# Attention kernel, one core: values padded to 128 weight columns, six probability buffers in place of nine

## The chip, the cores and the metric

The kernel runs on one core of one Trainium2 chip. The metric is the device time of the whole program in microseconds (us). TensorE (PE, its weight loads PEld) multiplies, VectorE (DVE), ScalarE (ACT) and GpSimd (POOL) do elementwise work, SyncE (SP) starts DMAs. Each engine takes its instructions in order; they wait for each other by semaphores.

## The reference, cut to what matters

The input is 2 sequences of 1024 tokens with 128 features. A half feed-forward (int4-rounded weights and a low-rank part) is added, then six post-norm transformer layers, then the half feed-forward again. In a layer the scores of masked pairs are zero, not minus infinity, so that a masked key still has the weight exp(0):

```python
def _sierpinski_mask(S):
    i = np.arange(S)
    return jnp.asarray((np.bitwise_and(i[:, None], i[None, :]) == 0).astype(np.float32))
...
scores = jnp.einsum('bhqd,bhkd->bhqk', q, k) * scale
scores = scores * smask
a = jax.nn.softmax(scores, axis=-1)
att = jnp.einsum('bhqk,bhkd->bhqd', a, v)
att = att.transpose(0, 2, 1, 3).reshape(Bx, Sx, Dx) @ wo + bo_
h = _ln(h + att, g1, be1)
ff = jax.nn.gelu(h @ w1 + b1_, approximate=False) @ w2 + b2_
h = _ln(h + ff, g2, be2)
```

There are 16 heads of 8 features. A query q sees a key k only where q & k == 0, so the kernel computes only those blocks.

## The kernel before

**Phases.** Twelve phases have attention work: phase 0 to 11, one for each layer and sequence in turn. A phase does three things at once: the attention of its sequence (`cur`), the tail of the other one's layer (`tb`: division, output projection, norms, MLP) and the projections and first pass of scores of the next (`nxt`). Phases 1 to 10 have all three. Phase 0 has no tail, phase 11 no next half. Phases 1 and 2, 3 and 4 and so on to 9 and 10 are the bodies of a loop on every engine (line 436), so the loop's jump lies behind phases 2, 4, 6, 8. The order within a phase is the list `FLOW` (lines 126 to 131), 78 places long; each engine walks through it and issues what belongs to it at a place.

**Sets and chunks.** Attention runs in four sets (`SETS`) of four heads, and each set in 16 chunks of up to 512 columns (`plan_chunks`, lines 39 to 52). A chunk holds pieces, one for each key group f of 32 keys: chunks 0 to 6 hold one piece of 512 columns, 7 to 11 two of 256, 12 and 13 four of 128, 14 two of 128 and four of 64, 15 one of 64 and one of 32. In this text (u,c) is chunk c of set u, and n = 16u + c.

**A chunk's way.** `second_pass` (line 721, matmuls of L736) makes its scores in one of two PSUM banks `s2`. `exp_scores` on ScalarE (L994) takes the exponential into a buffer of `probs`. `split_weights` on VectorE (L1428) subtracts its upper 16 bits, read as bf16, and writes the rest to `plo`. `weigh` on TensorE (line 758, matmuls of L747 and L753 in `weigh_with`) multiplies both halves with the placed values and adds the products in `sums`. The weights of these matmuls are `vbh[:, u, f, :]`, 96 columns: for 32 each the high half of the values, the low half, and ones that count the denominator. A piece whose f is from 1 to 15 is issued as two matmuls of half its columns, and each matmul has a weight load of its own. So chunk 12 has 8 matmuls of 64 columns in each of its two passes, chunk 13 has 4 of 128, chunk 14 has 2 of 128, 3 of 64 and 2 of 32, and chunk 15 one of 64 and one of 32.

**When a buffer is free.** `buffer_free` (line 421) lets the exponential and the split of chunk n wait until weighing n - `BUFS` is done. `probs` and `plo` have `BUFS` = 9 buffers. A second pass waits for the exponential two chunks before it (two banks).

**When a chunk is weighed.** `products` (line 172) puts weighing (u,c) four places behind its second pass (`LAG`), but at the head of sets 1 to 3 not before four places have gone by since the set before was done (`EVAC`), with two weighings at a place until it has caught up. So (u,0) and (u,1) are weighed at the place of second pass (u,7), behind it, and (u,2), (u,3) at the place of (u,8). In between, ScalarE and VectorE take the sums of the set before out of `sums` (lines 997 and 1430).

**Beside it.** A first pass finds the maxima: `max_scores` on TensorE (L717) and `reduce_max` on VectorE (L1406, L1409), with two banks `s1`; it runs for the phase's own second half in set 0 and for the next one's first half from (2,2) to (3,12). When a half is done its maxima are negated (L1417), turned (L782), copied by ScalarE (L1010), spread to rows by two groups of 8 matmuls (L791) and copied (L1019). In set 1 the queries and keys are projected (L688), cast (L978 on ScalarE, L1374 on VectorE), spread (L1382) and permuted (L984), and moved by DMA. In set 2 ScalarE takes masked sums (L1059, L1061) and an exponential `em` (L1053), and POOL multiplies with it (L1198, L1203). In set 3 the next values are cast (L1069, L1491) and placed in `vbh` by copies (L1112, L1120, L1245, L1254). ScalarE issues at a place first the exponential, then the rest.

**Ahead of the layers.** VectorE clears all of `vbh` (L1314) and ScalarE writes the ones (L950), before the first half feed-forward.

Of the kernel before, what the change touches and what calls it, by code (L numbers as in the profile page):

```python
# [8 lines left out]
BF16 = mybir.dt.bfloat16  # L9
# [4 lines left out]
P = 128  # L14
L, B, T, D, HID, NH = 6, 2, 1024, 128, 512, 16
HD = D // NH
SETS = 4
BUFS = 9
G = 32
BANK = 512  # L20
TILES = B * T // P
# [33 lines left out]
def in_chunk(c):  # L55
    return [x[1:] for x in PLAN if x[0] == c]
# [39 lines left out]
def queries(ap, f, bits, low=5):  # L96

    runs = free_runs(f, bits, low)
    names = "abcdefgh"[:len(runs)]
    v = ap.rearrange(f"p ({' '.join(names)}) -> p {' '.join(names)}",  # L100
                     **{k: 1 << n for k, (_, n) in zip(names, runs)})
    return v[(slice(None),) + tuple(slice(None) if free else 0 for free, _ in runs)]


def packed(ap, f, bits, low=5):

    runs = [n for free, n in free_runs(f, bits, low) if free]
    names = "abcdefgh"[:len(runs)]
    return ap.rearrange(f"p ({' '.join(names)}) -> p {' '.join(names)}",
                        **{k: 1 << n for k, n in zip(names, runs)})  # L110
# [12 lines left out]
EVAC = 4  # L123
SHIFT = SETS * CHUNKS % BUFS

# [96 lines left out]
def build(nc, x, wq, wk, wv, wo, w1, w2, acols, tcols, rows, lnf, fw, fbias, fa, fb,  # L222
          ident, masks, kextra, qrows, xrows, mrows, perm, mask7d, pos, nmask, x1d, out):
    with ExitStack() as ctx:
        def sb(name, shape, dt=F32):
            return ctx.enter_context(nc.sbuf_tensor(name, shape, dt))

        def psum(name, shape):
            return ctx.enter_context(nc.psum_tensor(name, shape, F32))
# [7 lines left out]
        sums = psum("sums", [P, T])  # L237
# [13 lines left out]
        ks = sb("ks", [P, SETS, G, 4, 32], F16)  # L251
        xq = sb("xq", [P, GA, 8 * QM * GB], F16)
        km = sb("km", [P, HALF, T], F16)
        vbh = sb("vbh", [P, SETS, G, 96], BF16)
        mx = sb("mx", [P, HALF, GM])
        mneg = sb("mneg", [P, HALF, GM], F16)
        mturn = sb("mturn", [P, QM * GM], F16)
# [1 line left out]
        perm_sb = sb("perm_sb", [P, GM], F16)  # L259
        probs = sb("probs", [P, BUFS, BANK])  # L260
        plo = sb("plo", [P, BUFS, BANK], BF16)
        em = sb("em", [P, T])
# [143 lines left out]
        class Phase:  # L406
# [11 lines left out]
            def buffer(self, n):  # L418
                return (n + self.shift) % BUFS

            def buffer_free(self, eng, n):

                if n >= BUFS:
                    eng.wait_ge(self.S.pv_done, n - BUFS + 1)
                elif self.prev_cur:
# [205 lines left out]
        def _(pe):  # L631
# [40 lines left out]
            def run(ph, n):  # L672
# [67 lines left out]
                def weigh_with(values, passes, dst, c):  # L740

                    for k, weights in enumerate(passes):
                        for at, f, q0, cnt in in_chunk(c):
                            pr = weights[:, at:at + cnt]
                            lhs = values[:, f, :]
                            if f == 0:
                                mm = pe.matmul(dst[:, q0:q0 + cnt], lhs, pr, start=(k == 0),  # L747
                                               stop=(k == len(passes) - 1), skip_group_check=True)
                                continue
                            halves = 1 if f & 16 else 2  # L750
                            for g in range(halves):
                                part = pr[:, g * (cnt // halves):(g + 1) * (cnt // halves)]
                                mm = pe.matmul(queries(dst[:, g * BANK:(g + 1) * BANK], f & 15, 4), lhs,  # L753
                                               packed(part, f & 15, 4), start=False, stop=True,
                                               skip_group_check=True)
                    return mm

                def weigh(u, c):
                    n = u * CHUNKS + c
                    if c == 0 and u:  # L760
                        pe.wait_ge(S.den_evac, u)
                        pe.wait_ge(S.num_evac, u)
                    elif c == 0 and ph.prev_cur:
                        pe.wait_ge(Z.den_last, 1)
                        pe.wait_ge(Z.num_evac, SETS)
                    if c == 0 and u == 0:
                        pe.wait_ge(Z.vb01_hi, CHUNKS)
                        pe.wait_ge(Z.vb01_lo, CHUNKS)
                    if c == 0 and u == 2:
                        pe.wait_ge(S.vb2, CHUNKS)  # L770
                    if c == 0 and u == 3:
                        pe.wait_ge(S.vb3, CHUNKS)
                    pe.wait_ge(S.p_ready, n + 1)
                    w = probs[:, ph.buffer(n), :]
                    pe.wait_ge(S.lo_ready, n + 1)
                    high = w.bitcast(BF16).rearrange("p (n two) -> p n two", two=2)[:, :, 1]
                    mm = weigh_with(vbh[:, u, :, :], (high, plo[:, ph.buffer(n), :]), sums[0:96, :], c)
                    mm.then_inc(S.pv_done, 1)

                def turn_max(s):  # L780
# [94 lines left out]
                for i, place in enumerate(FLOW):  # L875
# [8 lines left out]
                    if cur is not None:  # L884
                        for u, c in weigh_at[i]:
                            weigh(u, c)
# [736 lines left out]
```

## Time and profile before

| | us |
|---|---|
| median of 3 runs | 1694.08 |
| the runs | 1689.36, 1694.49, 1694.08 |
| the profiled execution | 1689.44 |
| its span | 1687.6 |

| engine | busy us (share of the span) |
|---|---|
| PE | 1291.9 (77%) |
| PEld (overlaps PE) | 985.1 (58%) |
| DVE | 1267.9 (75%) |
| ACT | 967.2 (57%) |
| POOL | 443.2 (26%) |

The granted TensorE clock is 0.864 of full speed in the mean. A phase with all three parts takes 128 to 132 us. Weighing is the largest part of TensorE's work: 2208 matmuls of 247 ns with the high halves and 2208 of 245 ns with the low ones (L753), and 192 more of 512 columns on L747. A matmul's time in these rows is that of one instruction with its way through the array; they overlap, so the pace of a series is read from the starts.

### The profile page before, as it was taken

To read this page: it belongs to the slowest core of one execution; us is meant where nothing else is said; L and a number is where in the kernel's file an instruction comes from. 1 tells how busy PE (TensorE), PEld (TensorE's weight loads), DVE (VectorE), ACT (ScalarE), POOL (GpSimd) and SP (SyncE) were. 2 spreads that over 40 slices of the span, in tenths; PEclk is the share of its full clock that TensorE was granted. 3 is DMA by queue.
4 is the path that set the end of the run, shared out by engine and by line. 5 is a ranking of instruction groups with operands and counts; after the bars stand their busy time and mean duration, and the time that the engine had idled before them with its cause. 6 is when DMAs were issued, how large, how long until landed. Compare 5 with 4: busy or idle time off the path is not lost.

```text
span 1687.6 us, 30746 instructions
## 1 busy us (share of the span) xinstructions
PE 1291.9 (77%) x10906; PEld 985.1 (58%) x10906; DVE 1267.9 (75%) x2483; ACT 967.2 (57%) x1749; POOL 443.2 (26%) x640
## 2 busy tenths in 40 slices
PE   3477888888787788787788788888777878877872
PEld 2145666666665666665656656657656656655651
DVE  6579769769769869768868858868957967966834
ACT  5166557557557557557556656656746656655621
POOL 5221321322313312302402402412312222233215
PEclk9589789789799899889889989979969979968985
DMA  2333303303303203212122221121230230320000
GB/s 63 95 65 88 65 1 67 65 1 88 65 3 66 48 19 73 49 32 61 25 48 47 52 56 37 32 65 23 65 66 7 62 65 1 87 61 1 3 27 25
DMA packets 62323, 78.93 MB, mean 47 GB/s; under 512 B 10232, under 2 KB 49160, under 8 KB 57292
## 3 DMA queue, kind: packets, MB, share of 16 engines
q1 hardware_dynamic: 62160, 76.79, 20.6%
q8 instruction: 98, 1.61, 0.4%
q14 instruction: 65, 0.53, 0.1%
HBM read 11.36 MB, written 2.10 MB: 8 GB/s over the span
## 4 chain that ended last, share of the span: by engine, by line
PE 47%; DVE 29%; issue 9%; ACT 8%; DMA 4%; POOL 2%; SPq 1%; DVEq 0%; ACTq 0%; POOLq 0%
DVE plo L1428 10%; PE sums L753 9%; DVE mx L1409 6%; PE s L860 6%; PE s L736 5%; PE s L717 5%; PE work L870 5%; PE sums L747 3%; DMA km<-xn 3%; ACT probs L994 2%; PE work L634 2%; PE work L818 2%; DVE stats L1288 2%; PE work L804 2%; PE work L832 2%
## 5 line engine op out<-in xcount | busy, mean ns | idle before, releaser
L994 ACT ACTIVATE probs<-s 128x512 f32<-128x512 f32 (+1 forms) x768 | 437.0, 575 | 378.5 <-PE s L736 366.6
L1428 DVE TENSOR_TENSOR plo<-probs 128x512 bf16<-128x512 f32 (+1 forms) x768 | 547.7, 729 | 112.8 <-ACT probs L994 87.4
L1409 DVE TENSOR_REDUCE mx<-s 128x1 f32<-128x512 f32 (+3 forms) x600 | 346.7, 593 | 153.3 <-PE s L717 147.5
L736 PE MATMUL s<-qs,ks 128*128 128x128 f16 (+4 forms) x1584 | 310.9, 284 | 56.7 <-ACT probs L994 35.2
L717 PE MATMUL s<-km,xq 68*128 68x128 f16 (+5 forms) x1584 | 231.7, 253 | 92.3 <-DVE mx L1409 68.5
L753 PE MATMUL sums<-probs,vbh 128*96 128x128 bf16 (+4 forms) x2208 | 288.2, 247 | 4.9 <-DVE plo L1428 2.7
L753 PE MATMUL sums<-plo,vbh 128*96 128x128 bf16 (+4 forms) x2208 | 281.8, 245 | 0.0
L717 PEld LDWEIGHTS s<-km,xq 68*128 68x128 f16 x1584 | 123.8, 118 | 200.4 <-DVE mx L1409 112.8
L753 PEld LDWEIGHTS sums<-probs,vbh 128*96 128x96 bf16 x2208 | 206.1, 136 | 46.9 <-issue 23.7
L753 PEld LDWEIGHTS sums<-plo,vbh 128*96 128x96 bf16 x2208 | 198.7, 136 | 2.1
L736 PEld LDWEIGHTS s<-qs,ks 128*128 128x128 f16 x1584 | 134.9, 105 | 102.3 <-ACT probs L994 57.8
L1150 POOL TENSOR_SCALAR rstd<-mv 128x4 f32<-128x4 f32 (+1 forms) x56 | 14.7, 262 | 603.7 <-DVE mv L1291 603.4
L1254 POOL COPY vbh<-v_hl 32x128 bf16<-32x128 bf16 x192 | 92.9, 484 | 229.1 <-issue 181.0
L860 PE MATMUL s<-ht,w_sb 128*128 128x512 f32 x192 | 118.8, 707 | 11.8 <-ACT ht L1026 11.4
L1026 ACT ACTIVATE ht<-work,tcols_sb 128x512 f32<-128x512 f32 x48 | 37.3, 777 | 118.8 <-PE work L634 118.8
L634 PE MATMUL work<-ident_sb,xn 128*128 128x128 f32 x192 | 42.3, 360 | 80.1 <-DVE xn L1482 73.9
L870 PE MATMUL work<-w_sb,hid 128*128 128x128 f32 x768 | 101.4, 275 | 0.0
L870 PEld LDWEIGHTS work<-w_sb,hid 128*128 128x128 f32 x768 | 93.5, 192 | 0.0
L1195 POOL MEMSET em<- 128x1 f32 x12 | 1.2, 98 | 348.8 <-ACT em L1053 348.8
L1047 ACT ACTIVATE hid<-s,tcols_sb 128x512 f32<-128x512 f32 x96 | 65.8, 687 | 36.9 <-PE s L860 36.4
L1151 POOL TENSOR_TENSOR rstd<-rstd,mhalf 128x4 f32<-128x4 f32 (+1 forms) x56 | 82.0, 1465 | 4.7
L634 PEld LDWEIGHTS work<-ident_sb,xn 128*128 128x128 f32 x192 | 28.3, 184 | 89.6 <-DVE xn L1482 80.8
(128 smaller groups left out, 1916.3 us busy)
## 6 DMA issues: line engine op xcount, KB each, us to landing
ks<-hid SPq DMA_DIRECT2D x96, 256.0 KB, 4.3
xq<-hid SPq DMA_DIRECT2D x48, 256.0 KB, 3.9
ks<-k4lo SPq DMA_DIRECT2D x48, 256.0 KB, 3.7
qs<-q_hl SPq DMA_DIRECT2D x144, 64.0 KB, 2.9
km<-xn SPq DMA_DIRECT2D x24, 128.0 KB, 4.9
w_sb<-in_w SPq DMA_DIRECT2D x12, 256.0 KB, 3.6
rows_sb<-in_rows SPq DMA_DIRECT2D x6, 256.0 KB, 3.7
h<-in_x SPq DMA_DIRECT2D x2, 512.0 KB, 4.3
```

The costliest lines, as they stand in the source:

```text
L634: last = pe.transpose(dst[:, i * P:(i + 1) * P], xn[:, 4 * g + i, :], ident_sb[:])
L717: mm = pe.matmul(o, xq[0:MROWS, f // GB, f % GB:8 * QM * GB:GB], rhs, start=True, stop=True)
L736: mm = pe.matmul(dst if f == 0 else packed(dst, f, 5), ks[:, u, f, :, :].rearrange("p i j -> p (i j)"), rhs, start=True, stop=True)
L753: mm = pe.matmul(queries(dst[:, g * BANK:(g + 1) * BANK], f & 15, 4), lhs, packed(part, f & 15, 4), start=False, stop=True, skip_group_che ...
L860: pe.matmul(s2[:, i % 2, :], w1_sb[:, c * P:(c + 1) * P], ht[:, tb * T + g * BANK:][:, 0:BANK], start=True, stop=True).then_inc(S.f1_ready, 1)
L870: mm = pe.matmul(W.bank(("f2", g))[:, i * P:(i + 1) * P], hid[:, c, t * P:(t + 1) * P], w2_sb[:, c, :], start=False, stop=(c == HC - 1), s ...
L994: act.activation(probs[:, ph.buffer(n), 0:used], s2[:, c % 2, 0:used], ACT.Exp, scale=SCALE).then_inc(S.p_ready, 1)
L1047: act.activation(hid[:, c, g * BANK:(g + 1) * BANK], s2[:, i % 2, :], ACT.Gelu, bias=tcols_sb[:, 1 + c:2 + c], scale=1.0).then_inc(S.hid_r ...
L1151: ins = pool.tensor_tensor(rstd[:, b, t], rstd[:, b, t], mhalf[:, t], ALU.pow)
L1254: pool.tensor_copy(dst, src).then_inc(S.vb01_lo, 1)
L1409: ins = dve.tensor_reduce(mx[:, s, g:g + k], s1[:, c % 2, at:at + k * n].rearrange("p (k n) -> p k n", n=n), AX_X, ALU.max)
L1428: dve.tensor_tensor(plo[:, ph.buffer(n), 0:used], w, high, ALU.subtract).then_inc(S.lo_ready, 1)
```

## The change

The tile `vbh` of placed values gets 128 columns for each key group instead of 96. Columns 96 to 127 hold the zeros of the first clearing. The matmuls of `weigh` so have 128 weight columns, and write all 128 partitions of `sums`. The tile is 8192 bytes longer in each partition; `BUFS` falls from 9 to 6, which frees 3 x 3072 bytes of `probs` and `plo`. `SHIFT`, the buffer at which odd phases begin, follows by its formula (from 1 to 4). No line of the schedule changes.

```diff
-BUFS = 9
+BUFS = 6
...
-        vbh = sb("vbh", [P, SETS, G, 96], BF16)
+        vbh = sb("vbh", [P, SETS, G, P], BF16)
...
-                    mm = weigh_with(vbh[:, u, :, :], (high, plo[:, ph.buffer(n), :]), sums[0:96, :], c)
+                    mm = weigh_with(vbh[:, u, :, :], (high, plo[:, ph.buffer(n), :]), sums[:], c)
```

## Rows read from the trace of the kernel before

**Rows 1.** The page, busy us of each engine, share of the span, instructions.
```profile
PE 1291.9 (77%) x10906; PEld 985.1 (58%) x10906; DVE 1267.9 (75%) x2483; ACT 967.2 (57%) x1749; POOL 443.2 (26%) x640
```
**Rows 2.** Windows of phase 6: stretch, its length, busy us (instructions), clock, DMA share, GB/s.
```profile
928.70:937.50 8.80, 7.49 (x77) 6.19 (x75) 8.80 (x11) 5.64 (x10) 4.91 (x3) 1.00 0.81 190
937.50:961.00 23.50, 17.85 (x203) 14.42 (x203) 23.09 (x42) 16.48 (x35) 6.91 (x13) 1.00 0.00 1
961.00:969.60 8.60, 5.65 (x66) 5.08 (x66) 3.95 (x5) 3.88 (x7) 6.13 (x6) 0.63 0.15 36
```
**Rows 3.** Weight loads by line and shape: busy us, mean ns, idle before.
```profile
L753 PEld LDWEIGHTS sums<-probs,vbh 128*96 128x96 bf16 x2208 | 206.1, 136 | 46.9 <-issue 23.7 <-ACT probs L994 5.4
L736 PEld LDWEIGHTS s<-qs,ks 128*128 128x128 f16 x1584 | 134.9, 105 | 102.3 <-ACT probs L994 57.8 <-issue 18.7 <-ACT hid L1047 9.1
```
**Rows 4.** Timeline of TensorE, phase 6: start us, length us, instruction.
```profile
899.92 0.42 PE L717 MATMUL s<-km,xq 68*128 68x64 f16 x8
900.18 0.24 PE L753 MATMUL sums<-probs,vbh 128*96 128x64 bf16 x2
...
941.36 0.51 PE L753 MATMUL sums<-probs,vbh 128*96 128x64 bf16 x8
...
942.06 0.38 PE L736 MATMUL s<-qs,ks 128*128 128x512 f16 x1
```
**Rows 5.** Chain that ended last, ends of phases 5 and 6: start us, us.
```profile
836.22 2.52 PE sums L753 x26
...
916.57 5.00 DMA km<-xn
...
922.02 0.66 PE sums L753 x14
...
963.00 1.23 PE sums L753 x16
...
967.36 2.20 issue
```
**Rows 6.** Timeline, phase 6, head of set 1.
```profile
905.08 0.60 ACT L994 ACTIVATE probs<-s 128x512 f32<-128x512 f32 x1
...
905.88 1.00 ACT L1010 COPY mturn<-s 64x1024 f16<-64x1024 f16 x1 [0.20 <-PE s L782]
...
906.24 0.38 PE L747 MATMUL sums<-plo,vbh 128*96 128x512 bf16 x1
...
907.84 0.43 PE L791 MATMUL s<-perm_sb,mturn 64*64 64x64 f16 x8
```
**Rows 7.** Timeline, phase 6, head of set 2.
```profile
928.06 0.59 ACT L994 ACTIVATE probs<-s 128x512 f32<-128x512 f32 x1
...
928.94 0.38 PE L747 MATMUL sums<-plo,vbh 128*96 128x512 bf16 x1
...
929.39 1.28 DVE L1428 TENSOR_TENSOR plo<-probs 128x512 bf16<-128x512 f32 x2
929.60 0.38 PE L736 MATMUL s<-qs,ks 128*128 128x256 f16 x2
...
930.57 1.05 ACT L1053 ACTIVATE em<-mrow 128x1024 f32<-128x1024 f16 x1
...
932.01 2.36 POOL L1198 TENSOR_TENSOR csum<-csum,em 128x1024 f32<-128x1024 f32 x1
...
932.39 2.53 DVE L1428 TENSOR_TENSOR plo<-probs 128x512 bf16<-128x512 f32 x1
```
**Rows 8.** Timeline, phase 6, head of set 3.
```profile
948.60 0.62 ACT L994 ACTIVATE probs<-s 128x512 f32<-128x512 f32 x1
...
950.40 0.38 PE L747 MATMUL sums<-plo,vbh 128*96 128x512 bf16 x1
...
951.95 0.68 DVE L1428 TENSOR_TENSOR plo<-probs 128x512 bf16<-128x512 f32 x1
```
**Rows 9.** Timeline, start of the program: the clearing of the placed values.
```profile
2.09 5.18 DVE L1314 MEMSET vbh<- 128x6144 uint32 x1 [2.09 <-issue]
```

## The prediction

> **What bounds the kernel now.** I read the page's busy shares first: TensorE is busy for 77% of the span and VectorE for 75% [rows 1], so no engine limits all of it, and the question is which of them sets each stretch. The windows of one phase answer that [rows 2]: from 928.7 to 937.5 VectorE is busy for all 8.80 us, from 937.5 to 961 for 23.09 of 23.5 us, while TensorE has gaps; from 961 to 969.6, the phase's end, VectorE does 3.95 of 8.6 us, TensorE works through its last weighings, and its granted clock is 0.63, which is a mix of the 2.4 and the 1.2 GHz level. Ten of the twelve phases (1 to 10) repeat this pattern to 0.01 us at the places used below; phase 0 lacks a tail and phase 11 a next half.
>
> **What wider weights give.** Loads of 128x96 bf16 take 136 ns each, loads of 128x128 f16 (`ks`) 105 ns [rows 3]: the wider load is the shorter one. Loads overlap matmuls, so the pace counts, not that difference. Chunk 12 has eight pieces of 64 moving columns in each pass; they start at 941.36 and the next matmul of another kind at 942.06, so 16 matmuls in 0.70 us, 44 ns each. The maxima's pieces of 64 columns under 128-column weights start at 899.92 and end where the next group starts, 900.18: 8 in 0.26 us, 33 ns [rows 4], at the same clock. At 2.4 GHz 64 columns take 27 ns at least. I take 30, near the row and above the floor: 14 ns less for each small piece. Pieces of 128 columns and more gain nothing, since their columns alone take 53 ns and more. By the code's plan a set has 30 small pieces: 16 in chunk 12, 10 in chunk 14, 4 in chunk 15, so 0.22 + 0.14 + 0.06 = 0.42 us a set, double that at 1.2 GHz. With 48 sets, 11 of them ending at the low level, TensorE does 48 x 0.42 + 11 x 0.42 = 25 us less. That is the ceiling.
>
> How much lies on the path? In set 2 none: VectorE fills 937.5 to 961 [rows 2]. At a phase's end the chain of waits runs through nothing but weighings and row maxima: 1.23 us for chunk 12's 16 pieces in phase 6, and 2.52 us for the last 26 matmuls in phase 5, then VectorE's sum from `sums` [rows 5]. In seven phases I count 0.84 us each, 5.9 us. In four, those at the loop's end (2, 4, 6, 8), the chain passes from chunk 12 by the row maxima and a DMA to 2.20 us of "issue" of TensorE's loop branch [rows 5], beside which chunks 13 to 15 are hidden: 0.4 us each, 1.6 us. In set 1 chunk 14 (0.66 us on the chain at 922.02) follows 5.00 us of the keys' DMA [rows 5]: 0.14 us x 11 = 1.5 us; chunks 12 and 13 lie beside that DMA and hide. Set 0's end in 0.1 to 1.3 us of waiting for the normalized rows. Phase 11, without maxima, has TensorE on the path in three sets: 1.2 us. Gain: 5.9 + 1.6 + 1.5 + 1.2 = 10.2 us.
>
> The Trainium skill (TensorE: Matmul & The Clock Gate, "LDWEIGHTS (loading the stationary operand)") prices a load by its columns, over 1.2, in ns; that speaks against this change, 107 ns instead of 80. The same page's "Weight-path perf modes" has a fast load when there are 128 weight columns and the type isn't fp32. The trace agrees with the second (105 against 136 ns [rows 3]). By the first alone the gain would be a loss of the size of the last rival below.
>
> **What six buffers cost.** The exponential of chunk n and its split wait until weighing n-6 is done instead of n-9. In the steady part a weighing is issued four places after its second pass, and no exponential there starts less than 0.8 us after weighing n-6 ended: nothing. But at the head of sets 1, 2, 3 the first weighing comes seven places late, and chunks 6, 7, 8 run ahead of it. Behind the waiting exponential ScalarE has, in order: in set 1 the copy of the turned maxima (L1010) and the cast of the queries (L978); in set 2 the masked sums (L1061), the next exponentials and `em` (L1053); in set 3 the cast of values (L1069).
>
> Set 1. The exponential (1,6) started at 905.08; weighing (1,0) has its last matmul at 906.24 and ends at 906.62, so it now starts at 906.7, 1.6 us later. ScalarE's next instruction starts about 0.5 us after it, so L1010 moves from 905.88 to 907.2 and ends at 908.2; the row maxima (L791), which wait for it, ran at 907.84 [rows 6]. TensorE had 1 us of slack there, so 0.4 to 0.5 us is left for it. The query cast and VectorE's low half behind it are 1.3 us late, but ScalarE's second row copy waits for TensorE, so the key permutation and the clear of the semaphores ahead of the keys' DMA move by 0.45. Value taken 0.45, ends 0 and 1.3.
>
> Set 2. The exponential (2,6) started at 928.06; weighing (2,0) ends at 928.94 + 0.38 = 929.32, so it now runs from 929.4 to 930.0. The second pass (2,8), at 929.60, moves to 930.05: 0.45 us. The masked sum then comes at 929.9 and exponential (2,7) at 930.5, done at 931.1. VectorE's two splits, back to back from 929.39 for 1.28 us, come at 930.1 and 931.2; the second started halfway, near 930.0, so VectorE loses 1.2 us where it had no gap. `em` moves from 930.57 to about 931.7, as exponential (2,8) must wait for weighing (2,2). POOL's product follows `em`: 932.01, 2.36 us. Beside it a split takes 2.53 us instead of 0.68, and ends 0.55 us after POOL's [rows 7]. So POOL's work, which releases VectorE, is 1.1 late too. Taken 1.1, ends 0.45 (TensorE's share alone) and 1.3. VectorE is full until 961 [rows 2], so it isn't won back: at most the 0.41 us of its gaps.
>
> Set 3. The exponential (3,6), at 948.60, must wait for weighing (3,0), 950.40 + 0.38, and ends at 951.45. VectorE splits this chunk at 951.95 only [rows 8]: it runs 2.7 us behind. The value cast behind the exponential runs from 951.4 to 952.0, and VectorE uses it only after that split of 0.68 us. Taken 0, ends 0 and 0.45.
>
> Together 1.55 us in each of 11 phases, 17 us. Phase 11 I put at 1.4 (weighing (1,0) runs at the low clock there). Cost 18.5 us, ends 11 x 0.45 = 5 and 11 x 3.05 = 34.
>
> **The rest.** Clearing `vbh` takes 5.18 us for 6144 words [rows 9], 6.9 for 8192; VectorE has over 2 us to spare there, since the first transposed half waits for ScalarE's `xn1`, itself held back by a DMA: nothing, 1.7 us if that cover is missing. The placing copies keep their shape. Writing 128 partitions of `sums` in place of 96 changes no column count: 0, and partitions 96 to 127 are not read.
>
> **Rivals.**
> A, the forecast: +18.5 - 10.2 = +8.3 us. Against the profiled execution (1689.44) 1697.7; the other two runs lie 5 us higher, and against the median of 1694.08 it gives 1702.4. I forecast the middle, 1700.
> B, break-even: cover that I can't see takes a few us (slack of set 1 whole, VectorE's gaps in set 3), +3 us: 1695. For it: DMA and TensorE reach set 2 within 0.5 us of each other.
> C, the faster side: the small pieces' time is on the path in sets 0 to 2 as well, 16 us gained, and only TensorE's own 0.9 us is lost in a phase, 10 us: -6, 1688. It decides if VectorE can make up the late splits in set 2. Against it: 8.80 of 8.80 us busy.
> D, the order behind the exponential takes all: 1.3 in set 1, 1.3 in set 2, 0.45 in set 3, 34 - 10 = +24, at most 1718, some 1712 if half of the excess comes.
> E, the change doesn't do what it says: the 128-column load paces like a longer one, 44 x 4/3 = 59 ns: 15 ns lost in place of 14 gained, so +18.5 + 11 = +30: 1724. Against it: 33 ns in rows 4.
>
> **Numbers.** A 0.37, B 0.29, C 0.17, D 0.13, E 0.04. A's own range is 1696 to 1706. The range 1686 to 1714 holds A, B, most of C and D's lower half. A measurement of this kernel can tell about 0.3% (5 us) from no change: faster by more than that 0.17 (C), within 0.30 (B and A's edge), slower 0.53.
>
> **What would show it.** The 96-column loads of 136 ns become 128-column ones near 100; chunk 12's 16 matmuls take 0.5 us instead of 0.70. Exponentials (1,6), (2,6), (3,6) start 0.1 us after the end of weighing (u,0), with "PE sums" as what ended ScalarE's wait. L1010 in set 1 is 1.3 us later against it, the row maxima only 0.45. In set 2 VectorE has gaps of some 1.2 us before the splits of chunks 6 and 7, and `em` is 1.1 us later. Phases without a loop's end lose about 0.6 us, those with it 1.1. It would be wrong if VectorE's window from 928.7 on took no longer, if set 1 lost over 1 us, or if the low clock came at other places.

## The result and the profile after

| | before | after |
|---|---|---|
| median, us | 1694.08 | 1683.64 |
| runs, us | 1689.36 to 1694.72 (5) | 1679.52 to 1687.12 (5) |
| the profiled execution | 1689.44 | 1687.12 |
| its span | 1687.6 | 1685.3 |
| its granted clock, mean | 0.864 | 0.879 |

The ratio is 0.9946, 95% interval 0.9922 to 0.9969: the changed kernel is 5 to 13 us faster, 10 in the medians. All ratios here leave out an execution that lies over 1.5% above its kernel's fastest. The forecast was 1700, 6 slower than the median before, and 1683.64 lies below the range's end of 1686. The profiled execution is the longest of the five, so that its span is only 2.3 us shorter.

The page's part of busy times, to hold against [rows 1], then the weight loads by line and shape against [rows 3]:

```profile
PE 1254.6 (74%) x10906; PEld 908.8 (54%) x10906; DVE 1271.0 (75%) x2483; ACT 968.0 (57%) x1749; POOL 444.9 (26%) x640
```
```profile
L753 PEld LDWEIGHTS sums<-probs,vbh 128*128 128x128 bf16 x2208 | 163.7, 102 | 60.8 <-issue 26.4 <-ACT probs L994 9.6
L736 PEld LDWEIGHTS s<-qs,ks 128*128 128x128 f16 x1584 | 130.9, 104 | 133.8 <-ACT probs L994 79.7 <-issue 32.7 <-ACT hid L1047 9.1
```

The same instructions, and TensorE busy 37.3 us less. The loads of `vbh` went from 136 to 102 ns, close to those of `ks` (104). The other engines are busy for as long as before, within 3.1 us.

**The weighing's pace.** TensorE's timeline, phase 6, chunk 12 (start us, length us, instruction), against [rows 4]:

```profile
937.99 0.40 PE L753 MATMUL sums<-probs,vbh 128*128 128x64 bf16 x8
938.23 0.39 PE L753 MATMUL sums<-plo,vbh 128*128 128x64 bf16 x8
938.46 0.38 PE L736 MATMUL s<-qs,ks 128*128 128x512 f16 x1
```

16 matmuls in 0.47 us, 29 ns each, where it was 44.

**The waits that six buffers add.** Timelines of phase 6 at the heads of sets 1, 2 and 3, to hold against [rows 6 to 8] (in brackets the idle time before, and what ended it):

```profile
901.74 0.38 PE L747 MATMUL sums<-plo,vbh 128*128 128x512 bf16 x1
...
902.16 0.60 ACT L994 ACTIVATE probs<-s 128x512 f32<-128x512 f32 x1 [1.45 <-PE sums L747]
...
902.65 0.99 ACT L1010 COPY mturn<-s 64x1024 f16<-64x1024 f16 x1
...
903.70 0.28 PE L791 MATMUL s<-perm_sb,mturn 64*64 64x64 f16 x3 [0.28 <-ACT mturn L1010]
```
```profile
924.55 0.38 PE L747 MATMUL sums<-plo,vbh 128*128 128x512 bf16 x1
...
924.97 0.60 ACT L994 ACTIVATE probs<-s 128x512 f32<-128x512 f32 x1 [1.20 <-PE sums L747]
...
925.62 0.39 PE L736 MATMUL s<-qs,ks 128*128 128x256 f16 x2 [0.25 <-ACT probs L994]
925.67 0.69 DVE L1428 TENSOR_TENSOR plo<-probs 128x512 bf16<-128x512 f32 x1 [0.59 <-ACT probs L994]
...
926.73 0.69 DVE L1428 TENSOR_TENSOR plo<-probs 128x512 bf16<-128x512 f32 x1 [0.37 <-PE sums L753]
...
927.21 1.05 ACT L1053 ACTIVATE em<-mrow 128x1024 f32<-128x1024 f16 x1
...
928.65 2.36 POOL L1198 TENSOR_TENSOR csum<-csum,em 128x1024 f32<-128x1024 f32 x1
...
929.14 2.41 DVE L1428 TENSOR_TENSOR plo<-probs 128x512 bf16<-128x512 f32 x1
```
```profile
947.03 0.38 PE L747 MATMUL sums<-plo,vbh 128*128 128x512 bf16 x1
...
947.44 0.60 ACT L994 ACTIVATE probs<-s 128x512 f32<-128x512 f32 x1 [2.30 <-PE sums L747]
...
948.58 0.68 DVE L1428 TENSOR_TENSOR plo<-probs 128x512 bf16<-128x512 f32 x1
```

Each of the exponentials (u,6) starts 0.03 to 0.04 us after weighing (u,0) has ended (924.55 + 0.38 against 924.97), after a wait of 1.45, 1.20 and 2.30 us. From weighing (2,0)'s last matmul to `em` it was 1.63 us (928.94 to 930.57) and is 2.66 (924.55 to 927.21): 1.03 more. VectorE has gaps of 0.59 and 0.37 us there. In set 3 the split at 948.58 has no wait in front of it.

**The phase's end.** Windows of the last weighings (stretch, length, busy us of PE, PEld, DVE, ACT and POOL, clock, DMA share, GB/s); the first row is before, the second after:

```profile
960.50:967.30 6.80, 5.60 (x65) 5.00 (x65) 2.22 (x4) 2.88 (x6) 6.46 (x6) 0.70 0.02 6
```
```profile
957.10:961.90 4.80, 3.38 (x65) 2.76 (x65) 2.54 (x5) 3.61 (x8) 4.58 (x4) 1.00 0.02 3
```

The stretches with the same 65 matmuls take 6.8 us at a granted clock of 0.70, and 4.8 us at 1.00. The change didn't aim at that. TensorE's timeline there, before and then after:

```profile
961.23 0.24 PE L782 MATMUL s<-ident_h,mneg 128*64 128x128 f16 x1 [1.58 <-DVE mneg L1417]
...
962.56 0.43 PE L791 MATMUL s<-perm_sb,mturn 64*64 64x64 f16 x8 [0.47 <-ACT mturn L1010]
962.93 0.66 PE L753 MATMUL sums<-probs,vbh 128*96 128x64 bf16 x8
...
966.98 0.32 PE L753 MATMUL sums<-plo,vbh 128*96 128x64 bf16 x2
969.55 0.59 PE L736 MATMUL s<-qs,ks 128*128 128x512 f16 x1 [2.25 <-issue]
```
```profile
957.85 0.24 PE L782 MATMUL s<-ident_h,mneg 128*64 128x128 f16 x1 [1.61 <-DVE mneg L1417]
...
959.19 0.43 PE L791 MATMUL s<-perm_sb,mturn 64*64 64x64 f16 x8 [0.49 <-ACT mturn L1010]
959.56 0.41 PE L753 MATMUL sums<-probs,vbh 128*128 128x64 bf16 x8
...
961.52 0.21 PE L753 MATMUL sums<-plo,vbh 128*128 128x64 bf16 x2
965.54 0.59 PE L736 MATMUL s<-qs,ks 128*128 128x512 f16 x1 [3.82 <-issue]
```

From the first weighing behind the row maxima to the last it was 4.05 us (962.93 to 966.98) and is 1.96. Two things are to be read from it. The pauses of TensorE just ahead, 1.6 and 0.5 us, are the same in both. And 1.6 us of the 2.1 saved are lost again at once: the next matmul, behind the loop's jump, waits 3.82 us in place of 2.25.

The chain that ended last, end of phase 6 after (start us, us, what), which answers to the last two lines of [rows 5]:

```profile
959.63 0.57 PE sums L753 x16
...
961.23 1.93 DMA qs<-mrow
963.16 2.38 issue
```

Chunk 12's 16 matmuls are on it with 0.57 us instead of 1.23; chunks 13 to 15 lie beside the DMA. Behind the DMA's landing the "issue" of the loop's jump is about as long as before (2.38 us, 2.20 in [rows 5]); in the kernel before the DMA landed (967.36) just as the weighings ended (967.30), so nearly all of TensorE's wait was the jump's.

Summed over all twelve phases, cut at the same instructions in both traces, after against before: last four chunks -22.6 us, from their end to the next phase's first matmul +13.4, from there to the first denominator matmul -5.8, set 0 with the MLP -3.0, set 1 +10.3, head of set 2 +5.6, the rest of sets 2 and 3 (9.39 and 21.2 us a phase) nothing to speak of. That makes -2.1 of the span's -2.3.

The experiments use these stretches. Set 1 runs from the first turned maxima (L782) to second pass (2,0), the head of set 2 from there to `em`. The last four chunks run from weighing (3,12) to the end of (3,15), median of the phases; "next" is the stretch from there to the next phase's first matmul, in phases without the loop's jump.

### The profile page after: what moved, and what is told of

The parts are those of the page before. It is cut to its first block, busy times and chain, and to the rows that moved or that the text cites. A ratio compares the mean times of both kernels' runs of the same rounds, so it can differ in the third digit from the quotient of the medians.

```text
span 1685.3 us, 30752 instructions
## 1 busy us (share of the span) xinstructions
PE 1254.6 (74%) x10906; PEld 908.8 (54%) x10906; DVE 1271.0 (75%) x2483; ACT 968.0 (57%) x1749; POOL 444.9 (26%) x640
## 3 DMA queue, kind: packets, MB, share of 16 engines
q8 instruction: 98, 1.61, 0.4%
## 4 chain that ended last, share of the span: by engine, by line
PE 44%; DVE 26%; ACT 12%; issue 11%; DMA 4%; POOL 2%; SPq 1%; ACTq 0%; DVEq 0%; POOLq 0%
DVE plo L1428 8%; PE sums L753 7%; PE s L860 6%; DVE mx L1409 6%; PE s L717 5%; PE s L736 5%; PE work L870 5%; ACT probs L994 4%; PE sums L747 2%; DVE stats L1288 2%; PE work L634 2%; PE work L804 2%; PE work L832 2%; DMA km<-xn 2%; PE work L818 2%
## 5 line engine op out<-in xcount | busy, mean ns | idle before, releaser
L753 PE MATMUL sums<-probs,vbh 128*128 128x128 bf16 (+4 forms) x2208 | 269.5, 237 | 8.5 <-DVE plo L1428 8.2
L753 PE MATMUL sums<-plo,vbh 128*128 128x128 bf16 (+4 forms) x2208 | 261.6, 235 | 0.0
L736 PEld LDWEIGHTS s<-qs,ks 128*128 128x128 f16 x1584 | 130.9, 104 | 133.8 <-ACT probs L994 79.7
L753 PEld LDWEIGHTS sums<-probs,vbh 128*128 128x128 bf16 x2208 | 163.7, 102 | 60.8 <-issue 26.4
L753 PEld LDWEIGHTS sums<-plo,vbh 128*128 128x128 bf16 x2208 | 155.9, 101 | 13.9
L1254 POOL COPY vbh<-v_hl 32x128 bf16<-32x128 bf16 x192 | 97.3, 507 | 229.2 <-issue 180.9
L1026 ACT ACTIVATE ht<-work,tcols_sb 128x512 f32<-128x512 f32 x48 | 37.3, 777 | 120.0 <-PE work L634 120.0
```

Source lines behind the costliest of these rows:

```text
L736: mm = pe.matmul(dst if f == 0 else packed(dst, f, 5), ks[:, u, f, :, :].rearrange("p i j -> p (i j)"), rhs, start=True, stop=True)
L1254: pool.tensor_copy(dst, src).then_inc(S.vb01_lo, 1)
```

## The experiments

Open after the traces: whether the wide loads gain more than counted, whether six buffers cost less, or whether both are as predicted and the end of the phase, no longer at the low level of the clock, brings the difference; and in that case which of the two edits moves the clock. Each expectation names the theories that it weighs.

**One part alone: six buffers.**
```diff
-BUFS = 9
+BUFS = 6
```


> The kernel before with six buffers in place of nine and 96 columns as they were. Theory 1 (the waits cost what the steps of the prediction say, and the gain at the phases' ends comes from the wider loads): some 14 us slower than before (1.2 us in sets 1 and 2 of each phase together), about 1706 us; the low clock still begins ahead of the last weighings in each phase, and the four last chunks take 4.4 us. Theory 2 (the waits shift TensorE's pauses and keep the clock up): about 1695 us, and the low clock comes after the phase's end in most phases.

Measured 1693.47 beside 1692.67, ratio 1.0007 [0.9993, 1.0021]: no change, where the costs of the prediction alone would make 18 us; of the two theories the second came true. Set 1 is longer by 0.59 us a phase, set 2's head by 0.81, and the last four chunks fell from 4.44 to 2.68 us, with 96 columns still. TensorE's timeline at the end of phase 6:

```profile
960.54 0.24 PE L782 MATMUL s<-ident_h,mneg 128*64 128x128 f16 x1 [1.57 <-DVE mneg L1417]
...
961.88 0.44 PE L791 MATMUL s<-perm_sb,mturn 64*64 64x64 f16 x8 [0.47 <-ACT mturn L1010]
962.24 0.55 PE L753 MATMUL sums<-probs,vbh 128*96 128x64 bf16 x8
...
964.68 0.24 PE L753 MATMUL sums<-plo,vbh 128*96 128x64 bf16 x2
```

2.44 us where it was 4.05, with the old loads: the granted clock is 1.00 from 962.2 to 965.0. Over the run its mean is 0.886. So the buffers alone bring it, in eight of the eleven phase ends; in the other three the low level begins 2.3 to 2.5 us before the end of the weighings.

**The other part alone, with nine and seven buffers.** These kernels need no room for more columns, so that the buffers can stay. They leave `vbh` at 96 columns and let each load read 128: its own 96 and the first 32 of the next group. The surplus lands in partitions 96 to 127 of `sums`, which nobody reads. The last group of set 1 so reads from set 2's values; the wait in the cut is for them, and its like stands in set 2 for those of set 3.
```diff
+        vbh_all = sb("vbh", [P, SETS * G * 96 + 32], BF16)
...
-                            lhs = values[:, f, :]
+                            lhs = vbh_all[:, (values * G + f) * 96:(values * G + f) * 96 + P]
...
+                    if c == CHUNKS - 1 and u == 1:
+                        pe.wait_ge(S.vb2, CHUNKS)
```


> Nine buffers, and 128 weight columns without more memory: a load reads its group's 96 columns and the next group's first 32, which go to partitions 96 to 127 of the sums and are read by nobody. Two waits on placed values of the next set come one chunk earlier, long after these were placed. Theory 1: sets 1 and 2 as before the change, the phases' ends as after it, some 14 us faster than after, 1668 to 1673 us. Theory 2: no faster than after by more than 5 us, and the low clock begins ahead of the last weighings as before.

> As the one with nine buffers, but seven. The exponential of chunk 7 of sets 1 to 3 then waits for the first weighing in place of that of chunk 6. Theory 1: set 1 loses nothing, as the turned maxima are copied behind chunk 6; set 2 loses at most 0.5 us a phase: 1670 to 1677 us. If the waits cost in proportion to the missing buffers, two thirds of the 14 us: 1679.

> The changed kernel itself once more, on the chip of the others, as their measure: 1680 to 1687 us. Theory of chance (where the low clock falls differs from execution to execution): the profile's phases have other places of low clock than in the first profile, and the first pieces of a phase differ by up to 3 us with it. Otherwise the places are the same in each phase.

Nine buffers: 1678.96, 0.9912 [0.9894, 0.9931]. Seven: 1675.73, 0.989 [0.9872, 0.9908]. The changed kernel again, beside them: 1683.96, 0.9945 [0.9924, 0.9967]. Wide loads alone gain 14 to 15 us, more than the 10.2 counted; going from nine to six then loses 5, and seven buffers lose nothing (set 1 and the head of set 2 as with nine: 13.89 and 10.93 us). The nine come out as the second theory has it, at its edge: 5.0 us faster than the changed kernel, not the 1668 to 1673 of the first. The changed kernel's second profile has nine of eleven ends at the high level like its first, but the exceptions are phases 2 and 7 where they were 3 and 7, so the place is in part chance. The end of phase 6 with nine:

```profile
956.86 0.45 PE L754 MATMUL sums<-probs,vbh 128*128 128x64 bf16 x8
957.13 0.61 PE L754 MATMUL sums<-plo,vbh 128*128 128x64 bf16 x8
...
960.04 0.24 PE L754 MATMUL sums<-plo,vbh 128*128 128x64 bf16 x2
```

The first eight still go at the high level (0.27 us to the next start), the rest doesn't (granted clock 0.50 from 957.2 to 960.2): 3.18 us in all, between the 1.96 above and before's 4.05. The low level falls into all eleven ends, but it begins 3.0 us (median) before the end of the weighings, not 4.1 to 5.4 as in the kernel before. The clock is in this kernel's gain too.

**One wait alone.** The kernel before with nine buffers, and one exponential a phase waiting as with six.
```diff
+                    if c == 6 and u in (1,):
+                        act.wait_ge(S.pv_done, CHUNKS * u + 1)
```


> The kernel before (nine buffers, 96 columns) with one wait more: the exponential (1,6) waits until weighing (1,0) is done, as six buffers would make it. By the steps of the prediction: from the first turned maxima to second pass (2,0) 0.45 us longer in each phase, 5 us in all, 1697 us; row maxima 0.45 us later. If set 1 carries all of six buffers' price there: 0.6 us longer, as with six buffers. Theory 2 (such a wait moves the low clock behind the phase's end): the last four chunks fall from 4.4 to below 3 us in most phases; otherwise they stay at 4.4.

> As wait_set1, but the wait is on exponential (2,6) for weighing (2,0). By the prediction 1.1 us longer from weighing (2,0) to the exponential em in each phase, 12 us in all, 1704 us, set 1 as before. Theory 2: the low clock moves behind the phase's end, and the total stays within 4 us of before.

Set 2 alone (`u in (2,)`): 1703.58, 1.0056 [1.0038, 1.0075], 9.6 us slower, where 12 were predicted for this part. Its head takes 11.87 us a phase (11.04 before), and the clock moved in three of the eleven ends of the profiled run, those of phases 1 to 3. Set 1 alone: 1690.32, 0.9966 [0.9942, 0.9989], not 3 us slower, as expected, but 3.6 faster, and its twelve runs spread from 1681.53 to 1709.18 along their clock: the five runs with a mean of 0.879 and more took 1681.5 to 1685.8, the two of 0.864 and 0.859 took 1695.6 and 1698.0. The profiled run is the longest of them, 1709.18, with the lowest clock, 0.851, so its phases don't say where the low stretches lie in the others. So one added wait alone is enough to change the clock in some executions (in 56 runs of the kernel before its mean never passed 0.869); which one does it in the changed kernel isn't settled.

**The clock held.** If the clock at the phases' ends is the cause, a kernel in which it doesn't fall there must show the costs bare. TensorE's two pauses ahead of the last weighings get 7 and 2 matmuls of 512 columns of which nobody reads the result.
```diff
+                def keep_busy(count):
+                    W.freed(pe, ("v", 1))
+                    for _ in range(count):
+                        pe.matmul(W.bank(("v", 1)), mask7[:], mask7[:].unsqueeze(1).to_broadcast([P, 4, P]),
+                                  start=True, stop=True, skip_group_check=True)
...
+                    if cur is not None and nxt is not None:
+                        for place, count in ((TURN_LAG, 7), (ROWS_LAG, 2)):
+                            if i == maxima_done(places, 0) + place:
+                                keep_busy(count)
```


> The kernel before with nine matmuls of 512 columns more in each of eleven phases, whose results nobody reads: seven (1.5 us at 2.4 GHz) while TensorE waits for the negated maxima near a phase's end, two (0.4 us) while it waits for their copy. They fill pauses of 1.6 and 0.5 us. If the pauses ahead of the last weighings bring on the low clock there: the clock stays high to the phase's end, the last four chunks take 2.6 us as in the six-buffer kernel instead of 4.4, 10 to 20 us less in all. If the pauses have no part in it: the low clock begins at +124 us as before, and the time is that of before or up to 5 us more.

> wide_seven with the same nine matmuls more in a phase. If the pauses bring on the low clock: 2.2 us for the last four chunks in place of 3.3, and 5 to 12 us less than wide_seven's 1676; otherwise 1676 to 1681.

> 128 columns, nine buffers, with the nine filling matmuls. Against fill_nine (1669.6) this is the price of the wide loads at the same places of the clock. By the prediction's steps, with the last chunks at the high level (0.42 us a phase there, 0.14 in set 1, 1.2 in phase 11, nothing in sets 0 and 2): 5 to 8 us less, 1662 to 1665. If the loads' gain was for its larger part the clock's: within 3 us of fill_nine.

> Six buffers, 96 columns, with the nine filling matmuls. Against fill_nine (1669.6) the same price of the waits: 1682 to 1687. Otherwise within 4 us of it.

> The changed kernel with the nine filling matmuls in each phase. With the clock's place held at each phase's end in all four kernels of this call's family, six buffers must show the price of their waits: 0.6 us in set 1 and 0.7 in set 2 of 11 phases, so 12 to 16 us more than fill_wide_seven's 1667: 1679 to 1683. If the waits themselves cost little and only the clock's place differs, within 4 us of fill_wide_seven.

| kernel | median, us | ratio [95%] | the same, not filled |
|---|---|---|---|
| 96 columns, nine | 1669.58 | 0.9845 [0.9821, 0.9870] | 1694 |
| 96 columns, six | 1690.95 | 0.9989 [0.9980, 0.9999] | 1693.47 |
| 128 columns, nine | 1667.14 | 0.9848 [0.9834, 0.9862] | 1678.96 |
| 128 columns, seven | 1667.24 | 0.9824 [0.9798, 0.9850] | 1675.73 |
| 128 columns, six (the change) | 1681.50 | 0.9932 [0.9919, 0.9945] | 1683.64 |

The first and the fourth ran on one chip, the other three on another, and the unfilled ones on further chips; each ratio is to the kernel before on the same chip.

TensorE's timeline and the window of the kernel before with filling, end of phase 6 (L783 is the filling):

```profile
947.29 1.67 PE L783 MATMUL work<-mask 128*128 128x512 bf16 x7
949.03 0.24 PE L788 MATMUL s<-ident_h,mneg 128*64 128x128 f16 x1
...
949.73 0.59 PE L783 MATMUL work<-mask 128*128 128x512 bf16 x2
950.37 0.44 PE L797 MATMUL s<-perm_sb,mturn 64*64 64x64 f16 x8
950.73 0.55 PE L753 MATMUL sums<-probs,vbh 128*96 128x64 bf16 x8
...
953.18 0.24 PE L753 MATMUL sums<-plo,vbh 128*96 128x64 bf16 x2
```
```profile
948.00:953.80 5.80, 5.31 (x72) 3.78 (x70) 2.87 (x6) 3.50 (x8) 5.52 (x5) 1.00 0.01 3
```

The clock is 1.00, the weighings take 2.45 us, and so it is in all eleven such ends (none in the kernel before, eight with six buffers alone, nine in each of the changed kernel's two profiles). Filling is worth 24 us to the kernel before (26 by the ratios), 12 (11) to wide loads with nine buffers, and 2 to 3 where there are six. With the ends held at the high level the changed kernel is 12 us slower than the one before (1681.5 against 1669.6, two chips; 15 by the ratios), and on one chip six buffers cost 14.4 us against nine (1681.50, 1667.14), with 128 columns. It is the ends alone that are held: in set 0 the low level takes 20 to 22 us a phase in every one of these traces, filled or not.

Of the expectations, the one for six buffers with 96 columns was missed (1682 to 1687 expected, 1690.95 measured). The two for 128 columns with nine buffers stood against each other, 1662 to 1665 if the loads pay by themselves, within 3 us of 1669.6 if their larger part was the clock's; 1667.14 is the second.

**More filling.** Seven more such matmuls behind the last weighing, in 128 columns with seven buffers.
```diff
+                    if place == ("end", 5) and cur is not None and nxt is not None:
+                        keep_busy(7)
```


> fill_wide_seven with seven filling matmuls more behind the last weighing of each phase, where TensorE waits 0.8 to 3.8 us for a DMA or the loop's branch. If the low clock at +0.1 to 1.7 us of each phase comes from that pause: it begins later or not at all in the phases without a loop's end, and 3 to 10 us less than fill_wide_seven's 1667. If not: 1667 to 1672.

1667.67, 0.9856 [0.9838, 0.9875]: nothing beside 1667.24. The low level still begins between 2 us before the next phase's first matmul and 3 us behind it. There it lies in part beside the wait for the queries, but this filling didn't remove it.

## Why the prediction was wrong

**What wider weights give: the pieces right, part of the path wrong.** The load and the 30 ns a piece came as said (102 ns, 29 ns). Of the last four chunks 0.42 us at the high and 0.84 at the low level were to go; with the clock held it is 0.50 (2.68 to 2.17), at the low level 0.98 (4.56 to 3.58). But where I counted all of it in phases without the loop's end, over half is given back right behind, since the next phase's first matmul waits for the queries' DMA and not for the weighings: "next" grows from 1.37 to 1.63 us. With nine buffers and the ends held, wide loads so gain some 0.25 us at such an end. That makes 2.4 us in the medians (1669.6 to 1667.1), which lie on two chips; the ratios, 0.9845 and 0.9848, show no gain, and their intervals reach 2 to 4 us to either side, so a gain isn't shown. With six it is 9.5 on one chip (1690.95 to 1681.50), near the 10.2 counted, but by luck: 0.53 us a phase of it lie in set 0, which I had as hidden, and 0.21 in set 2's head, where set 1's last chunks are weighed. Why set 0 takes it only with six buffers wasn't tried.

**What six buffers cost: right, near enough.** Set 1: 0.45 taken, 0.58 measured (13.91 to 14.49). Set 2: 1.1 taken for `em`, 1.03 measured. Of it 0.81 is left in the stretch with 96 columns (11.04 to 11.85), as the wait for the keys ahead absorbs a part, and 0.65 with 128 (11.69), where the loads' gain lies against it. Set 3: 0 taken, 0 measured; ScalarE's wait of 2.30 us costs nobody a thing. Behind the three late ones the closest exponential, (2,9), had started 0.42 us after weighing (2,3) ended, not 0.8 as I wrote; it still didn't have to wait. In all 18.5 us were predicted; 14.4 (128 columns, one chip) and 21 (96 columns, two chips) measured where the ends are held. The rival in which everything behind the exponential pays has no support, nor has that of the load that paces longer.

**The step that failed** is in the count of the ends: "With 48 sets, 11 of them ending at the low level". I read the clock of 0.63 in [rows 2] as a property of the phase's end, priced the pieces by it and put what its moving is worth at nothing, without a reason. It belonged to the timing instead. In the kernel before the low level begins 123 to 125 us into each phase from 1 to 10, 4.1 to 5.4 us before the last weighing ends. In the changed kernel nine of eleven ends are free of it; it begins within 2 us of the next phase's first matmul and lasts 7 to 14 us instead of 17 to 20. In phase 6 that takes 2.1 us from the last chunks, some 0.5 of which is the loads', and gives part of it back as waiting; what remains, with the shorter starts of the phases, turns the +12 to +15 of the held ends into -10. The fillings say it from the other side: to hold the ends at the high level is worth 24 us before and 2 after. The prediction had named it as what would make it wrong, but gave it no case and no chance. A row that could have warned stood there: 2.52 us on the chain for the last 26 matmuls [rows 5]. From the first start to the last end, chunks 13 to 15 took 2.58 us in the kernel before and take 1.48 with filling, the loads being the same, so their level alone was worth 1.1 us a phase.

The faster side's mechanism, rival C, isn't what happened either: VectorE did not make up the late splits, since the head of set 2 stayed 0.65 us longer and the stretch behind it as long as before (9.39 us).

**What stays open.** Why six buffers move the low level, and why the same pauses (1.61 and 0.49 us) are followed by the low level in one phase and not in another. The changed kernel at the end of phase 3, TensorE's timeline:

```profile
570.81 0.24 PE L782 MATMUL s<-ident_h,mneg 128*64 128x128 f16 x1 [1.61 <-DVE mneg L1417]
...
572.15 0.63 PE L791 MATMUL s<-perm_sb,mturn 64*64 64x64 f16 x8 [0.49 <-ACT mturn L1010]
572.71 0.61 PE L753 MATMUL sums<-probs,vbh 128*128 128x64 bf16 x8
...
576.05 0.24 PE L753 MATMUL sums<-plo,vbh 128*128 128x64 bf16 x2
577.10 0.59 PE L736 MATMUL s<-qs,ks 128*128 128x512 f16 x1 [0.80 <-DMA qs<-mrow]
```

There it takes 3.34 us where phase 6 took 1.96, at the low level from the row maxima on. Here too the shorter wait behind it (0.80 us) shows what the high clock's gain is given back to. That what TensorE does in these pauses has a part in it is shown by the filling; that it isn't all of it, by this row.

## What to carry to other kernels

Read the granted clock by stretch before pricing anything in it, and give its going or coming a case of its own: an edit that only shifts waits can be worth or cost more by the clock than by its own sum. To compare two versions by their own costs, hold the clock first in the stretch that they share, with idle matmuls in TensorE's pauses; here that was also the largest gain (24 us of 1694, nine added matmuls a phase), larger than the change itself. Weight loads of 96 columns can be widened to 128 by letting them read their neighbour, which needs no more than 32 columns at the tile's end; it pays where small pieces are on the path. Buy buffers only up to the wait that bites: seven were as good as nine, six cost 14 us.

## What the runs showed of the hardware

- With 128x96 bf16 weights the loads take 136 ns and small matmuls pace at 44 ns; with 128x128 it is 102 and 29 ns, at the same clock. The Trainium skill (TensorE: Matmul & The Clock Gate, "Weight-path perf modes") has the fast load at 128 columns, and the trace agrees; its load price by columns ("LDWEIGHTS (loading the stationary operand)") doesn't hold here, since the wider load is the shorter.
- One added wait of ScalarE at the head of set 1, some 62 us ahead of the end of the weighings (905.08 against 967.30 in phase 6), spread eleven runs of one kernel over mean clocks from 0.859 (1698.0 us) to 0.884 (1683.1 us); the twelfth, profiled one had 0.851 (1709.2 us). In 56 runs of the kernel before it lay between 0.853 and 0.869.
- At the loop's jump TensorE's first matmul came after 3.82 us of idle time in the changed kernel and 2.25 before, the jump being the same. The chains put 2.38 and 2.20 us of it behind the landing of the DMA `qs<-mrow`, the rest before it. Where there is no jump, the first matmul of the changed kernel comes 0.24 us behind that landing (phases 3 and 5). That the landing is what starts the jump's part is the chain's reading; no run tried it.
